# A transformer layer whose score pairs, value products and both ends are put in a new order

## What was changed

The products with the values leave their fixed fourth slot for a list of places (VALUES_AT): mostly three slots apart, three times in twelve to sixteen slots, with the tasks moved to the gaps. Fillers, matmuls whose results are not used, are added ahead of the first scores (30 of 512 columns), beside the first row maxima (two of 384 columns each, on half of the rows), and behind the second-norm transpose of the last batch. Near the end, expert products of the batch before the last get other slots, those of both late batches get other banks, the biases of some are put into their banks early, and VectorE sums three token tiles of the last batch expert by expert after everything else.

```diff
 LEAD = 31
-FIRST_TILES = 27
+FIRST_TILES = 28
 CATCH_UP = 2
-PV_PHASE = 3
-WARM_FIRST, WARM_LAST = 40, 10
+WARM_FIRST, WARM_LAST, WARM_COPY = 40, 10, 2
+WARM_LOADS, WARM_MAXIMA, WARM_SLOTS = 30, 2, 5
 GATE_STEPS = 17
 MIX_STEPS = 5
 W_DMAS, LATE_DMAS = 3, 2
...
 TASKS = (
-    (5, "e1a", -2, "D"), (5, "e1b", -2, "A"), (7, "ctx1", -1, "D"), (9, "rows1", 0, "A"), (9, "ctx_t", -1, "A"),
-    (13, "proj", -1, "D"), (17, "v", 1, "D"), (21, "xn_t", 2, "A"), (21, "rows2", 0, "A"), (25, "q", 2, "A"),
-    (29, "k", 2, "A"), (31, "xn2_t", -1, "A"), (33, "logits", -1, "D"), (38, "e2a", -2, "D"), (38, "e2b", -2, "A"),
-    (41, "rows3", 0, "A"), (43, "ctx0", 0, "D"), (45, "e3a", -2, "D"), (45, "e3b", -2, "A"), (53, "rows0", 1, "A"),
-    (57, "e0a", -1, "D"), (57, "e0b", -1, "A"),
+    (4, "e1a", -2, "D"), (4, "e1b", -2, "A"), (4, "ctx1", -1, "D"), (6, "rows1", 0, "A"), (11, "ctx_t", -1, "A"),
+    (13, "v", 1, "D"), (15, "e2a", -2, "D"), (15, "e2b", -2, "A"), (17, "proj", -1, "D"), (20, "xn_t", 2, "A"),
+    (21, "rows2", 0, "A"), (28, "xn2_t", -1, "A"), (28, "q", 2, "A"), (28, "k", 2, "A"), (30, "logits", -1, "D"),
+    (37, "e3a", -2, "D"), (37, "e3b", -2, "A"), (40, "rows3", 0, "A"), (43, "ctx0", 0, "D"), (51, "e0a", -1, "D"),
+    (51, "e0b", -1, "A"), (53, "rows0", 1, "A"),
 )
 
-FIRST_BODY = {"xn_t": 42, "q": 45, "k": 48}
-
-LAST_BODY = {"e1a": 1, "e1b": 1, "e2a": 2, "e2b": 2, "e3a": 17, "e3b": 17}
-
-LAST_BATCH = {"e1b": "e2a", "e2a": "e3a", "e2b": "e1b", "e3a": "e2b"}
-
-PV_AT = {1: 4, 0: 36}
-STATS_AT, AGGR_AT, VAR_AT = 3, 4, 5
-STATS2_AT, AGGR2_AT, VAR2_AT = 19, 20, 21
-GATE_AT, GATE_EXP_AT = 33, 35
-POOL_ORDER = ("split1", "mix1", "x_bias", "biases", "norm", "split2", "norm2", "ksplit", "split3", "mix2", "qsplit",
+FIRST_BODY = {"xn_t": 41, "q": 45, "k": 48, "rows0": 53}
+
+SOON = {"e0a": 53, "e0b": 53, "e1a": 61, "e1b": 61}
+LAST_BODY = {"e2a": 9, "e2b": 13, "e3a": 22, "e3b": 26}
+
+LAST_BATCH = ("e1a", "e2a", "e3a", "e0a", "e0b", "e1b", "e2b", "e3b")
+
+EARLY_BIASES = ("e0a", "e0b", "e1a")
+BIAS_BESIDE = {"e2a": "e1b", "e3a": "e2b"}
+LAST_AT = 35
+
+
+VALUES_AT = (8, 11, 13, 20, 23, 26, 32, 35, 38, 45, 47, 50, 56, 59, 62, 66)
+PV_AT = {1: 2, 0: 35}
+STATS_AT, AGGR_AT, VAR_AT = 10, 11, 12
+STATS2_AT, AGGR2_AT, VAR2_AT = 18, 19, 20
+GATE_AT, GATE_EXP_AT = 33, 36
+POOL_ORDER = ("split1", "biases", "mix1", "x_bias", "norm", "split2", "norm2", "ksplit", "split3", "mix2", "qsplit",
               "split0", "mix3", "mix0")
+POOL_LATE = ("split1", "x_bias", "mix1", "split2", "norm2", "split3", "mix2", "mix3", "mix0", "late1")
+POOL_LAST = ("x_bias", "late2", "norm2", "late3", "mix0")
...
-    def slot_of(body, slot, name):
-        return {-1: FIRST_BODY, B: LAST_BODY}.get(body, {}).get(name, slot)
+    def place_of(slot, name, b, lag):
+
+        if b == B - 1 and name[0] == "e":
+            return B, LAST_AT + LAST_BATCH.index(name)
+        if b == B - 2 and name in SOON:
+            return B - 1, SOON[name]
+        if b == B - 2 and name in LAST_BODY:
+            return B, LAST_BODY[name]
+        return b - lag, FIRST_BODY.get(name, slot) if b - lag == -1 else slot
+
+    placed = [(place_of(slot, name, b, lag), name, b) for slot, name, lag, _ in TASKS for b in range(B)]
 
     def tasks_at(body, s):
 
-        return [(LAST_BATCH.get(name, name) if body + lag == B - 1 else name, body + lag)
-                for slot, name, lag, _ in TASKS if slot_of(body, slot, name) == s and 0 <= body + lag < B]
+        return [(name, b) for place, name, b in placed if place == (body, s)]
+
+    def summed_last(name, b):
+
+        return b == B - 1 and name[0] == "e" and name[1] != "0"
+
+    def values_at(body, s):
+
+        if body == B:
+            return [(B - 1, beat) for beat in range(BEATS) if VALUES_AT[beat] >= SLOTS and s == 0]
+        return [(b, beat) for b in (body - 1, body) for beat in range(BEATS)
+                if 0 <= b < B and SLOTS * b + VALUES_AT[beat] == SLOTS * body + s]
...
-        def ring_of(name, b):
+        def ring_of(name, b, body):
             if b == B - 1 and name[0] == "e":
-                return "A" if name[1] == "0" else "D"
-            if b == B - 2 and name == "e3a":
-                return "A"
+                return "A" if name in ("e0a", "e0b", "e2b", "e3b") else "D"
+            if body >= B - 1 and name[0] == "e":
+                return "D"
             return next(ring for _, other, _, ring in TASKS if other == name)
...
                     sync.wait_ge(mixed, MIX_STEPS * (QT * b + (1 if b == B - 1 else QT)))
                     if b == B - 1:
-                        d_taken(sync, "e3b", b)
+                        for t in range(1, QT):
+                            sync.wait_ge(last_mixed[t], NE)
                     sync.dma_start(out_v[:, b, :], y[:, :, :].rearrange("p t d -> p (t d)")).then_inc(y_free, 16)
...
-                                   ALU.mult).then_inc(mixed, 1)
-                pool.wait_ge(mixed, n + 1)
+                if (f"e{t}b", b) in a_at:
+                    raw = slice(4 if (f"e{t}a", b) in d_at else 0, NE)
+                    four = [P, raw.stop - raw.start, P]
+                    pool.tensor_tensor(prod[:, t % 2, raw, :], prod[:, t % 2, raw, :],
+                                       combine_w[:, b % 2, t, raw].unsqueeze(2).to_broadcast(four),
+                                       ALU.mult).then_inc(mixed, 1)
+                    pool.wait_ge(mixed, n + 1)
+                    steps = 1
+                else:
+                    steps = 2
                 pool.tensor_tensor(sum4[:, :, :], prod[:, t % 2, 0:4, :], prod[:, t % 2, 4:8, :], ALU.add)\
-                    .then_inc(mixed, 1)
+                    .then_inc(mixed, steps)
...
-            def last_sums(half):
+            def last_sums():
 
                 b = B - 1
-                for e in range(4 * half, 4 * half + 4):
+                dve.wait_ge(y_free, 16 * b)
+                dve.wait_ge(gate, GATE_STEPS * B)
+                for e in range(NE):
                     for t in range(1, QT):
-                        at = d_at[f"e{t}{'ab'[half]}", b]
-                        bank = d_bank[at % ND]
-                        if e % 4 == 0:
-                            dve.wait_ge(d_filled, at + 1)
-                            if half:
-                                d_taken(dve, f"e{t}a", b)
-                        else:
-                            dve.wait_ge(last_mixed[t], 3 * half + e % 4)
-                        step = V.scalar_tensor_tensor(
-                            out=y[:, t, :], in0=bank[:, P * (e % 4):P * (e % 4) + P], scalar=combine_w[:, b % 2, t, e:e + 1],
-                            in1=y[:, t, :] if e else x1[:, b % 2, t, :], op0=ALU.mult, op1=ALU.add)
-                        step.then_inc(last_mixed[t] if e % 4 < 3 else d_done, 1)
+                        name = f"e{t}{'ab'[e // 4]}"
+                        if e % 4 == 0 and (name, b) in a_at:
+                            a_made(dve, name, b)
+                        elif e % 4 == 0:
+                            d_made(dve, name, b)
+                        if e > 0:
+                            dve.wait_ge(last_mixed[t], e)
+                        V.scalar_tensor_tensor(
+                            out=y[:, t, :], in0=e_tile(name, b)[:, P * (e % 4):P * (e % 4) + P],
+                            scalar=combine_w[:, b % 2, t, e:e + 1],
+                            in1=y[:, t, :] if e else x1[:, b % 2, t, :], op0=ALU.mult, op1=ALU.add)\
+                            .then_inc(last_mixed[t], 1)
...
-            def keep_warm(moving, n):
+            def keep_warm(moving, n, bank=a_bank[0]):
                 for _ in range(n):
-                    T_.matmul(a_bank[0][:, 0:moving.shape[-1]], identity_bf[:, :], moving, start=True, stop=True)
+                    T_.matmul(bank[:, 0:moving.shape[-1]], identity_bf[:, :], moving, start=True, stop=True)
 
...
                 strip, pair, queries = strip_of(idx)
+                if u == 0:
+
+                    keep_warm(warm_tile[:, :], WARM_LOADS, pv_bank)
                 if idx == 0:
...
+            def fill_half():
+
+                for _ in range(WARM_MAXIMA):
+                    T_.matmul(pv_bank[:, 0:3 * P], identity_bf[0:64, :], warm_tile[0:64, 0:3 * P], start=True, stop=True)
 
...
+            biased = set()
+
             def expert_biases(b, name):
 
                 bank, _ = bank_free(b, name)
                 half = e_of(name)[1]
                 rows = slice(64 * half, 64 * half + 64)
                 T_.matmul(bank[:, :], ones3[rows, :], eb_rows[rows, :], start=True, stop=False)
+                biased.add((name, b))
 
             def task(b, name):
                 if name[0] == "e":
-                    paired = b < B - 1
-                    if not paired:
+                    if (name, b) not in biased:
                         expert_biases(b, name)
-                    elif name[2] == "a":
-                        expert_biases(b, name)
```

(42 more changed lines are left out.)

## The computation

```python
x = x + attention(layernorm(x))   # 16 heads of 8, softmax over 512 keys
x = x + experts(layernorm(x))

# experts:
gate_probs = softmax(x @ gate_w.T + gate_b)                # 10 outputs
weights, selected = top_k(gate_probs, 2)
combine_w = one_hot(selected) @ (weights of true experts, normalised)   # [:, :8]
expert_out = einsum('td,edh->teh', x, expert_w) + expert_b
out = einsum('te,teh->th', combine_w, expert_out)
```

## Baseline

| what | value |
|---|---|
| time, median of 3 | 500.41 us (500.2 to 501.51) |
| the profiled execution's own time | 501.82 us, span in the profile 500.0 us |
| busy, share of the span | TensorE 457.8 us (92%), VectorE 428.4 (86%), ScalarE 336.1 (67%), GpSimd 277.0 (55%) |
| chain that ended last | TensorE 73%, VectorE 14%, ScalarE 10% |
| granted TensorE clock, mean | 0.964 |
| row maxima on VectorE | 512, mean 680 ns |
| exponentials on ScalarE | 512, mean 597 ns |

### Profiler output for the unedited kernel

The page is one execution under the profiler, slowest core; times in us unless marked ns, Lnnn a source line. Parts: engine busy times, 40 slices in busy tenths (PEclk is TensorE's granted clock), DMA queues, the critical chain, the costliest instruction groups (busy, mean ns, idle before and its releaser), DMA issues.

```text
span 500.0 us, 8457 instructions
## 1 busy us (share of the span) xinstructions
PE 457.8 (92%) x2802; PEld 143.8 (29%) x2802; DVE 428.4 (86%) x914; ACT 336.1 (67%) x643; POOL 277.0 (55%) x418
## 2 busy tenths in 40 slices
PE   5489998899999999999999999999999999999795
PEld 4121322322233322332233222332233223222331
DVE  7889889999999899989999999989899998930365
ACT  3026888787778767776778677777777677777220
POOL 7748271345464666647674666547543374336473
PEclk9675999999999999999999999999999999999879
DMA  8301100200021002200120002200220000000000
GB/s 259 125 21 53 60 1 24 91 24 3 13 86 40 3 10 83 67 1 3 52 85 22 3 24 70 67 2 1 71 85 3 3 23 3 3 2 22 1 16 26
DMA packets 19497, 19.38 MB, mean 39 GB/s; under 512 B 3831, under 2 KB 17021, under 8 KB 19454
## 3 DMA queue, kind: packets, MB, share of 16 engines
q1 hardware_dynamic: 18654, 18.19, 11.0%
q10 hardware_dynamic: 800, 0.66, 0.4%
HBM read 3.23 MB, written 2.10 MB: 11 GB/s over the span
## 4 chain that ended last, share of the span: by engine, by line
PE 73%; DVE 14%; ACT 10%; issue 2%; POOL 0%; DMA 0%; DVEq 0%; POOLq 0%; ACTq 0%
PE pv_bank L864 22%; PE a_bank L840 15%; DVE neg_max L641 9%; PE d_bank L851 7%; PE d_bank L940 7%; ACT probs L575 7%; PE a_bank L940 6%; PE a_bank L907 3%; PE d_bank L882 2%; ACT xn_t L538 2%; PE d_bank L936 2%; PE d_bank L927 1%; PE d_bank L911 1%; PE a_bank L827 1%; PE d_bank L917 1%
## 5 line engine op out<-in xcount | busy, mean ns | idle before, releaser
L641 DVE TENSOR_REDUCE neg_max<-d_bank 128x1 f32<-128x512 f32 x512 | 324.7, 680 | 24.9 <-PE d_bank L851 24.4
L575 ACT ACTIVATE probs<-a_bank 128x512 f32<-128x512 f32 x512 | 275.7, 597 | 69.9 <-PE a_bank L840 68.9
L851 PE MATMUL d_bank<-k_rows,q_rows 64*128 64x512 bf16 x512 | 165.7, 395 | 11.3 <-DMA k_rows<-qk_parts 7.8
L840 PE MATMUL a_bank<-q_rows,k_rows 64*128 64x512 bf16 x512 | 160.3, 387 | 12.6 <-ACT probs L575 7.9
L864 PE MATMUL pv_bank<-probs,v_ones 128*32 128x512 f32 x1024 | 137.3, 608 | 0.5 <-ACT ctx_raw L534 0.5
L840 PEld LDWEIGHTS a_bank<-q_rows,k_rows 64*128 64x128 bf16 x512 | 34.6, 94 | 167.5 <-ACT probs L575 121.8
L449 POOL TENSOR_TENSOR prod<-prod,combine_w 128x512 f32<-128x512 f32 (+1 forms) x29 | 31.9, 1100 | 73.3 <-DVE prod L679 70.9
L538 ACT COPY prod<-a_bank 128x512 f32<-128x512 f32 x31 | 18.2, 586 | 39.7 <-PE a_bank L940 39.7
L423 POOL TENSOR_TENSOR max_parts<-neg_max,zeros 128x16 bf16<-128x16 f32 x32 | 7.1, 222 | 66.8 <-DVE neg_max L641 66.7
L851 PEld LDWEIGHTS d_bank<-k_rows,q_rows 64*128 64x128 bf16 x512 | 34.3, 94 | 32.7 <-DVE neg_max L641 23.0
L940 PE MATMUL d_bank<-w_exp,xn_t 128*128 128x512 f32 x66 | 38.6, 669 | 0.0
(11 more groups left out here) (117 smaller groups left out, 477.0 us busy)
## 6 DMA issues: line engine op xcount, KB each, us to landing
q_rows<-qk_parts SPq DMA_DIRECT2D x96, 64.0 KB, 2.1
k_rows<-qk_parts SPq DMA_DIRECT2D x86, 64.0 KB, 2.1
x_all<-x SPq DMA_DIRECT2D x8, 256.0 KB, 6.3
layer_out<-y SPq DMA_DIRECT2D x8, 256.0 KB, 2.0
k_rows<-qk_parts ACTq DMA_DIRECT2D x10, 64.0 KB, 2.1
w_exp<-experts SPq DMA_DIRECT2D x1, 512.0 KB
q_rows<-max_rows SPq DMA_DIRECT2D x32, 16.0 KB
q_rows<-zero_rows SPq DMA_DIRECT2D x6, 64.0 KB
```

Of the source, the lines that this page charges most:

```text
L575: act.activation(probs[:, a % NPROBS, :], a_tile("st", a)[:, :], ACT.Exp).then_inc(a_done, 1)
L641: V.reduce_max(neg_max[:, n % 2, t, c:c + 1], d_tile("s", u)[:, :], AX_X, negate=True)\
L840: T_.matmul(a_tile("st", a)[:, :], k_rows[b % 2][strip, pair, keys], q_rows[b % 2][strip, pair, :], start=True, stop=True).then_inc(a_fill ...
L851: T_.matmul(d_tile("s", u)[:, :], q_rows[b % 2][strip, pair, queries], k_rows[b % 2][strip, pair, :], start=True, stop=True).then_inc(d_fi ...
```

## Timing with the edit

New time over old: 0.9757, so faster.

| | before | after |
|---|---|---|
| time, median of 4 | 500.96 us (500.20 to 501.74) | 488.73 us (488.60 to 489.07) |
| profiled execution, its span | 501.82 us, 500.0 us | 488.75 us, 486.9 us |
| granted clock, mean | 0.964 | 0.996 |

The ratio after to before is 0.9757, with a 95% interval of 0.9738 to 0.9776. The profiled execution of the kernel before lies about 1 us above its median, so the two traces differ by 13.1 us where the medians differ by 12.2.

The account below looks back on a forecast made before the run. TensorE was taken to set the time in the steady part, VectorE close behind. Savings of 3 (middle), 2 (front), 4.4 and 5 us (end) made about 14 us, so 486.5 us, range 479 to 494.

Parts of the forecast that it names:

- The end: End of the program: expert products moved behind the last product with the values and earlier sums, 9.4 us gained together.
- 4.4 us for two pairs of expert products taken from ahead of the last product with the values: End: two pairs between 461.13 and 465.60 move behind that product, into waits of the chain, saving 4.4 us.
- 5 us for sums that start earlier and wait for no bank: Last batch: each expert product gets a bank without waiting, and earlier biases and fillers start VectorE's sums sooner: 5 us.
- The bank wait: Last sums on VectorE: 2.9 us of waiting for a bank between 491.94 and 494.85, removed by the new order.
- The clock: Last batch, expert products at the low clock: earlier biases and fillers start the sums perhaps 2 us sooner.
- The middle: Steady part: pairs in threes lose most of TensorE's waits for exponentials, 3 us saved, 0 to 6 possible.
- The front: Front, 24 to 36 us: fillers hold the clock and return VectorE's idle time and some around it, 2 us.
- The way to the other side: Front and each batch: fillers delay first scores 6 us, bunched tasks starve VectorE 2 us; near 513 us, slower 0.07.

## Looking back

### Why the forecast of 486.5 us was right, and where its steps missed

The kernel went from 500.96 to 488.73 us, ratio 0.9757 (0.9738 to 0.9776), where the forecast had 486.5 within 479 to 494. It named the right three places. The main cause of the gain is the end of the program, 6.8 of 12.2 us: with the new front and middle but the end of before the kernel took 495.52 us. The new middle is worth 3.2 us (with the old slots in the middle alone put back: 491.91 us) and the fillers at the front 1.3 (taken out alone: 490.06 us in the median). These three add up to 11.3 of 12.2 us. Each is a difference of two medians whose ratios carry intervals of about 1 us either way, so the front's 1.3 is not clear of noise.

That the forecast came within 2.2 us of the result is in part luck: one term of the end came to nothing, another was too small by 1.5 us, and the middle got its size by another way than the one counted.

**The end, forecast 9.4 us, measured 6.8.** The forecast had two terms, and both sizes missed.

*4.4 us for two pairs of expert products taken from ahead of the last product with the values.* This came to about nothing in sum. Only one pair left: the other was put at slot 61 of the last batch, still ahead of that product. Between ScalarE's copies of pv_bank after the seventh and the eighth batch, TensorE's expert products number 4 + 20 before (source line of the expert product, busy and instructions of TensorE and of its weight loads, clock, DMA share, GB/s):

```profile
413.50:439.18 25.68, 1.82 (x4) 0.51 (x4) 1.00 0.01 3
439.18:466.67 27.49, 9.92 (x20) 3.39 (x20) 1.00 0.03 11
```

and 8 + 12 after, where a pair is four of them:

```profile
408.13:435.90 27.77, 3.97 (x8) 1.36 (x8) 1.00 0.01 2
435.90:459.62 23.72, 6.49 (x12) 1.87 (x12) 1.00 0.04 13
```

Measured against the kernel with the old end but the new front and middle, from the last exponential to the last copy of pv_bank 3.6 us went (5.4 to 1.8), the last batch of exponentials grew by 2.1 (49.2 to 51.3), and the way from that copy to the logits grew by 1.5 (12.1 to 13.6). In that way GpSimd's mixes of the batch before now stand ahead of its step for the second norm, and VectorE waits 1.92 us for this step instead of 0.98. The forecast counted what left one place and not what the same diff put in the others.

*5 us for sums that start earlier and wait for no bank.* This was too small: from the logits' copy to the end of the program it is 20.2 us with the old end and 13.8 after, 6.5 us less. With the old end (and the new front and middle) the gate was done at 481.31 us, and two of VectorE's sums still waited behind it:

```profile
482.24 0.61 DVE L706 SCALAR_TENSOR_TENSOR y<-d_bank,combine_w,x 128x128 f32<-128x128 f32 x2 [0.93 <-DMA layer_out<-y]
483.38 0.35 DVE L706 SCALAR_TENSOR_TENSOR y<-d_bank,combine_w,x 128x128 f32<-128x128 f32 x1 [0.54 <-PE d_bank L957]
```

So the gate, the store of the batch before (layer_out), which the forecast also left out, and the slow products end within about 2 us of each other there, and the bank waits follow. What was tried is each of three limits put back alone, the gate's by other work on GpSimd:

- The bank wait. With two expert products waiting for a bank again the kernel took 491.00 us, 2.3 longer. The forecast read 2.9 from the gap in the chain between 491.94 and 494.85. VectorE stood still for 1.78 us of it, since sums ran in between:

```profile
493.47 0.35 DVE L696 SCALAR_TENSOR_TENSOR y<-d_bank,combine_w,y 128x128 f32<-128x128 f32 x1 [0.76 <-PE d_bank L940]
494.85 2.67 DVE L696 SCALAR_TENSOR_TENSOR y<-d_bank,combine_w,y 128x128 f32<-128x128 f32 x10 [1.02 <-PE d_bank L940]
```

- The clock. The forecast gave earlier biases and fillers 2 us for an earlier start of the sums. Without any fillers at the end the clock stood at 0.50 (1.2 GHz) from 474 to 480 us, the last product ended 3.7 us later (3.2 when measured from the last copy of pv_bank), and the time was 490.87 us, 2.1 longer. The size fits, but the first sum did not start later for it (478.49 instead of 478.03 us, where the last copy of pv_bank came 0.46 later too); later sums waited for their products. Ten of the twelve fillers were there before the change, and with them and the old end the clock stood at 0.50 from 474 to 480 us as well. So neither these ten in the old order, nor the new order without fillers, held the clock; what the two new fillers add to the ten was not tried alone.
- The gate, which the forecast left out. It took 7.7 us before and 4.75 after, because VectorE's steps with two inputs in SBUF stood still while GpSimd mixed the batch before. The change moved part of that mixing ahead and gave its multiplications to VectorE. With GpSimd kept busy during the gate the kernel took 491.08 us, 2.35 longer, with gate steps of 0.73 to 0.96 us instead of 0.20.

These three add up to 6.8 us, about the 6.5 of this stretch. None was taken away alone from the old end, so what each gives there by itself is not shown.

**The middle, forecast 3 us from fewer waits on exponentials, measured 3.2.** The size held by luck, the reason failed. Runs of three pairs did halve the waits on exponentials (4.1 to 2.1 us between 100 and 420 us), but waits for row maxima (0.3 to 2.5) took their place: VectorE was as close a limit as the row of busy times said, 52 of 56 us. All waits listed for TensorE in that stretch add up to 6.0 us before, to 6.4 with the old middle put back and to 6.3 after. A steady batch gained 0.38 us. By the start times of the matmuls in one steady batch the tasks take about 0.8 us less (0.5 of it in the expert products, 0.3 in transposes and projections that now follow one another) and the pairs 0.4 more. That is arithmetic on one batch: why the middle is faster is not shown by a run, and which slot gives what was not tried.

**The front, forecast 2 us, measured 1.3 in the median.** The reason held: without the fillers the clock from 20 to 36 us stood at 0.58 instead of 1.00 and VectorE waited for scores. In the profiled execution it cost 3.8 us; why the four executions differ (489.77 to 492.58 us) stays open.

**The way to the other side, fillers at half the clock that delay the first scores by 6 us and bunched tasks that starve VectorE by 2 us in each batch,** did not happen. A steady batch got shorter. On TensorE after the change:

```profile
12.55 6.42 PE L864 MATMUL pv_bank<-warm_tile,identity_bf 128*128 128x512 bf16 x29
20.23 0.40 PE L891 MATMUL d_bank<-k_rows,q_rows 64*128 64x512 bf16 x2 [1.26 <-DMA k_rows<-qk_parts]
```

The fillers ran at full clock (1.00 from 12 to 20 us), straight behind the projections, and ended 1.26 us before the rows for the first scores had landed.

### What to carry to other kernels

When a chain at the end of a program is shortened, list every limit close to it (here, within about 2 us, the last product, the free bank, the store of the buffer, the other engine's work beside it): where two end at nearly the same time, removing one gives only the distance to the next. Work that a diff takes from one place has to be followed to where it is put; here one of two expert pairs stayed ahead of the point that it was thought to leave. A wait that is removed in a pipeline with two engines near their limit can come back as a wait for the other one, as here 2.0 us less for exponentials and 2.2 more for row maxima, so count the sum of the waits, not the one that was aimed at. And fillers are judged with the work around them: ten left the clock at 0.50 in one order of the drain, where twelve in another order, with expert products between, kept it at 1.00 from 458 to 480 us.

### What was not expected of the hardware

A VectorE step of 40 elements in each partition that takes 0.20 us took 1.82 us beside a GpSimd multiplication of 1.90 us, in the kernel with the old end, and ended within 0.06 us of it. This befell steps with two inputs in SBUF; reductions with one input kept 0.20 us, and the last sums, which take one input from PSUM, kept 0.267 us beside GpSimd's last mix. It seems to go the other way too: after the change a GpSimd step of 0.46 us took 1.00 us from 467.27, beside a VectorE subtraction of 0.68 us with both inputs in SBUF. The Trainium skill, SBUF — State Buffer, "Who interferes with whom", states that a VectorE instruction with two SBUF inputs contends with a GpSimd instruction that reads SBUF, that the order of issue decides which of the two blocks, and that reductions never contend. The rows agree on the first point and show no reduction above 0.20 us in the gate. On the order they agree where the starts lie apart: GpSimd's multiplication began 0.14 us ahead of the step of 1.82 us, and the three additions put beside the gate began 0.13 to 0.36 us ahead of the steps of 0.73 to 0.96 us. For the GpSimd step of 1.00 us the starts lie 0.01 us apart, too close to tell which came first.
